# The opening of an attention and experts kernel: batch 0's moments and the first norm's columns first, clearing and constants in the next step

**Profile.** The page is one execution under the profiler, slowest core; times in us unless marked ns, Lnnn a source line. Parts: engine busy times, 40 slices in busy tenths (PEclk is TensorE's granted clock), DMA queues, the critical chain, the costliest instruction groups (busy, mean ns, idle before and its releaser), DMA issues. The chain is left out here.

```text
span 1127.6 us, 24624 instructions
## 1 busy us (share of the span) xinstructions
PE 893.4 (79%) x7421; PEld 823.2 (73%) x7421; DVE 854.7 (76%) x2277; ACT 652.5 (58%) x1377; POOL 666.6 (59%) x874
## 2 busy tenths in 40 slices
PE   3377999999999999987204777999999999665662
PEld 3256888888888888876203667999999999665662
DVE  7254788888888888885304888999999988458887
ACT  1244677777777777655103666777788877422220
POOL 6321225666666666757740567777777777634544
PEclk9978999999999999998556999999999999888887
DMA  4297889989989999943229886666666664278984
GB/s 128 36 105 93 118 123 157 183 182 182 182 175 183 182 181 181 176 139 120 106 94 327 284 288 212 180 196 195 195 193 198 194 190 129 95 280 304 308 284 171
DMA packets 148739, 204.40 MB, mean 181 GB/s; under 512 B 19859, under 2 KB 125565, under 8 KB 148608
## 3 DMA queue, kind: packets, MB, share of 16 engines
q1 hardware_dynamic: 122848, 147.47, 55.3%
q0 software_dynamic: 21408, 51.18, 15.3%
q10 hardware_dynamic: 4352, 4.20, 1.1%
HBM read 96.52 MB, written 80.80 MB: 157 GB/s over the span
## 5 line engine op out<-in xcount | busy, mean ns | idle before, releaser
L1116 POOL DMA_INDIRECT yk_scratch<-y_sb,iw x254 | 265.2, 1044 | 126.6 <-ACT y_sb L1174 63.0
L1374 PE MATMUL ps_gu<-x_hi,gu_s 128*96 128x256 f32 x1272 | 274.9, 301 | 52.2 <-DVE act L1355 42.6
L1374 PEld LDWEIGHTS ps_gu<-x_hi,gu_s 128*96 128x96 f32 x1272 | 196.0, 172 | 54.9 <-issue 39.0
L305 POOL DMA_INDIRECT xs_scratch<-rows,slot_u x192 | 193.0, 1005 | 59.4 <-issue 54.6
L597 DVE TENSOR_REDUCE mx<-ps 128x2 f32<-128x512 f32 x256 | 174.9, 684 | 70.3 <-PE ps L826 67.7
L454 ACT ACTIVATE pt<-ps 128x512 f32<-128x512 f32 x256 | 153.1, 608 | 83.9 <-PE ps L840 78.6
L1374 PE MATMUL ps_gu<-x_lo,gu_s 128*96 128x256 f32 x636 | 185.8, 292 | 0.0
L838 PE MATMUL ps<-q_st,k_st 128*128 128x256 f32 x512 | 139.9, 296 | 8.4 <-ACT pt L454 7.7
L840 PE MATMUL ps<-nmx,sel 128*128 128x256 f32 x512 | 133.2, 282 | 0.0
L1374 PE MATMUL ps_y<-wd_s,a_hi 96*128 96x256 f32 x636 | 122.5, 286 | 6.2 <-DVE a_lo L1358 5.1
L826 PE MATMUL ps<-k_st,q_st 128*128 128x256 f32 x512 | 115.8, 308 | 7.0 <-DVE mx L597 4.6
(11 more groups left out here) (197 smaller groups left out, 2090.3 us busy)
## 6 DMA issues: line engine op xcount, KB each, us to landing
xin<-xs_scratch SPq DMA_DIRECT2D x127, 264.0 KB
wres<-yk_scratch SPq DMA_DIRECT2D x16, 1536.0 KB, 6.8
wres<-in_wall SPq DMA_DIRECT2D x7, 1280.0 KB, 7.1
xs_scratch<-padt SPq DMA_DIRECT2D x33, 264.0 KB, 4.1
q_st<-qk_hi SPq DMA_DIRECT2D x64, 128.0 KB
k_st<-qk_hi SPq DMA_DIRECT2D x64, 128.0 KB
q_st<-qk_lo SPq DMA_DIRECT2D x64, 128.0 KB
k_st<-qk_lo SPq DMA_DIRECT2D x64, 128.0 KB
```

The lines of the kernel that those rows point to most:

```text
L305: g.indirect_dma_start(out=xs_dram, out_offset=bass.IndirectOffsetOnAxis(ap=slot_u[:, n.p, j, k:k + 1], axis=0), in_=rows[:, n.p, j, k], i ...
L1116: g.indirect_dma_start(out=yk_dram, out_offset=bass.IndirectOffsetOnAxis(ap=iw[:, c % IB, i, 0:1], axis=0), in_=y_sb[:, c % YB, i], in_off ...
L1374: ins = t.matmul(out, a, b, start=start and i == 0, stop=stop and i == len(terms) - 1)
```

**Old kernel.**

- time, median of 3 runs: 1132.63 us (1131.4 to 1137.47)
- profiled execution, its own time: 1129.36 us
- its span in the trace: 1127.6 us
- TensorE (PE) busy: 893.4 us, 79%
- VectorE (DVE) busy: 854.7 us, 76%
- ScalarE (ACT) busy: 652.5 us, 58%
- GpSimd (POOL) busy: 666.6 us, 59%
- TensorE busy in 0-10, 10-20, 20-30 us: 0.72, 9.67, 0.00 us
- TensorE busy in 30-40, 40-50, 50-60 us: 1.54, 6.85, 1.88 us
- TensorE busy in 100-130, 130-160 us: 28.81, 28.95 us

**Reference program.**

```python
mod = (_silu(L0_c) @ L0_wmod).reshape(L0_c.shape[0], 6, 1, -1)
sa, ca, ga, sb, cb, gb = (mod[:, 0], mod[:, 1], mod[:, 2], mod[:, 3], mod[:, 4], mod[:, 5])
ga = (2 * (ga >= 0) - 1) * jnp.maximum(jnp.abs(ga), 0.25)
gb = (2 * (gb >= 0) - 1) * jnp.maximum(jnp.abs(gb), 0.25)
h = _layernorm(x, axis=-1) * (1 + ca) + sa
x = x + ga * _L0_attn_ref(h, ...)      # q, k (rotated), v, softmax over 256 keys, output projection
h = _layernorm(x, axis=-1) * (1 + cb) + sb
x = x + gb * _L0_ffn_ref(h, ...)       # sigmoid gate, top 6 of 32 experts, shared expert
```

**Modification.** The modulation is cut in two: the first norm's 4 of 12 column groups (16 matmuls of 48) are loaded, multiplied and evacuated in step 0, the other 8 in step 1. In VectorE's list batch 0's moments come first; silu, rotation, the first columns, the weight split and the biases follow in step 0; the fill of v_aug, the other columns, the clearing of the stacks and the routing base follow in step 1, after batch 1's moments. GpSimd's constants move to the end of step 1, the selector is built from a small tile and widened by one copy, and of `rows` only the last 8 of 264 columns are cleared. ScalarE's Sin and the transposed modulation move into the steps. The loads are reordered: first columns, small vectors, weights, other columns.

```diff
 # SyncE
-            sp.dma_start(wmod_sb, wmod.rearrange("(k p) n -> p k n", p=P)).then_inc(s["mod_loaded"], 16)
-            for i, w in enumerate((wqT, wkT, wvT, woT)):
-                sp.dma_start(w_raw[:, i], w.rearrange("(k p) n -> p k n", p=P)).then_inc(s["w_loaded"], 16)
+            wmod_cols = wmod.rearrange("(k p) n -> p k n", p=P)
+            sp.dma_start(wmod_sb[:, :, 0:NORM1 * P], wmod_cols[:, :, 0:NORM1 * P]).then_inc(s["mod1_loaded"], 16)
...
+            for i, w in enumerate((wqT, wkT, wvT, woT)):
+                sp.dma_start(w_raw[:, i], w.rearrange("(k p) n -> p k n", p=P)).then_inc(s["w_loaded"], 16)
+            sp.dma_start(wmod_sb[:, :, NORM1 * P:6 * D], wmod_cols[:, :, NORM1 * P:6 * D]).then_inc(s["mod2_loaded"], 16)
 # GpSimd
-            g.memset(rows[:], 0.0).then_inc(s["rows_set"], 1)
+            def constants():
+                g.tensor_copy(sel[:], sel_f[:].unsqueeze(2).broadcast_to([P, MG, P])).then_inc(s["sel_set"], 1)
...
+                g.memset(rows[:, :, :, :, D:RW], 0.0).then_inc(s["rows_set"], 1)
...
+                if m.n == 1:
+                    constants()
 # ScalarE
+                    if first(m) and i == 14:
+                        act.wait_ge(s["rot_step"], 6)
+                        a.activation(trig[:], rot[:], ACT.Sin).then_inc(s["trig_done"], 1)
 # VectorE
-            for st in (q_st, k_st):
-                v.memset(st[64:P].bitcast(F32), 0.0).then_inc(s["rest_zero"], 1)
-            v.memset(v_aug[:], 1.0).then_inc(s["v_ones"], 1)
...
-                        if first(m):
-                            modulation()
+                    if first(m) and h == 7:
+                        silu()
+                        rotation()
+                        modulation1()
+                        weights()
+                        trigonometry()
+                    if m.n == 1 and h == 7:
+                        v.memset(v_aug[:], 1.0).then_inc(s["v_ones"], 1)
+                        modulation2()
+                        for st in (q_st, k_st):
+                            v.memset(st[64:P].bitcast(F32), 0.0).then_inc(s["rest_zero"], 1)
...
 # TensorE
-            for j in range(12):
-                for k in range(KD):
-                    ins = t.matmul(pm[:, j * B:(j + 1) * B], wmod_sb[:, k, j * P:(j + 1) * P], cT_sb[:, k],
-                                   start=k == 0, stop=k == KD - 1)
-            ins.then_inc(s["mod_ready"], 1)
+            pe.wait_ge(s["mod1_loaded"], 16)
+            modulate(0, NORM1).then_inc(s["mod_ready"], 1)
...
+                    if m.n == 1 and i == 2:
+                        pe.wait_ge(s["mod2_loaded"], 16)
+                        pe.wait_ge(s["mod_done"], 1)
+                        modulate(NORM1, 12).then_inc(s["mod_ready"], 1)
```

More of the change, by code:

```diff
@@ L38 @@
 ROUND = 12582912.0
+NORM1 = 4
 STACK_AT = (((0, 32), (16, 48)), ((0, 16), (32, 48)))
@@ L141, in attention @@
         rows = sb("rows", [P, 2, TT, TOPK, RW])
-        sel_f = rows.rearrange("p a t k c -> p (a t k c)")[:, 0:MG * P].rearrange("p (h c) -> p h c", h=MG)
+        sel_f = sb("sel_f", [P, MG])
         wmod_sb = pt.rearrange("p a b c -> p (a b c)")[:, 0:KD * 6 * D].rearrange("p (k n) -> p k n", k=KD)
@@ L173, in attention @@
         ps_m = [ctx.enter_context(nc.psum_tensor(f"ps_m{i}", [P, 2, 256], F32)) for i in range(3)]
-        names = """c_loaded mod_loaded w_loaded b_loaded ident_zero ident_done iota_int iota_done
-            c_exp_done silu_c mod_ready mod_done mod_step rot_step trig_done wsplit bias_done sel_step
+        names = """c_loaded mod1_loaded mod2_loaded w_loaded b_loaded late_loaded ident_zero ident_done iota_done
+            silu_c mod_ready mod_done mod_step rot_step trig_done wsplit bias_done sel_step
             sel_set nmx_set rest_zero consts_stored v_ones moments_set
@@ L207, in _ @@
             sp.dma_start(rot[:, 1], helix).then_inc(s["b_loaded"], 16)
[L208 to L214, removed]
+            for i, w in enumerate((wqT, wkT, wvT, woT)):
+                sp.dma_start(w_raw[:, i], w.rearrange("(k p) n -> p k n", p=P)).then_inc(s["w_loaded"], 16)
+            sp.dma_start(wmod_sb[:, :, NORM1 * P:6 * D], wmod_cols[:, :, NORM1 * P:6 * D]).then_inc(s["mod2_loaded"], 16)
+            sp.dma_start(bv_row[:], bv.partition_broadcast(P)).then_inc(s["late_loaded"], 16)
+            sp.dma_start(gw[:], gate_w.rearrange("(k p) e -> p k e", p=P)).then_inc(s["late_loaded"], 16)
             def step(n0, n1, n2, n3, n4, n5, n6, m):
                 if m.n == 2:
+                    sp.wait_ge(s["pad_set"], 2)
+                    sp.dma_start(xs_dram[E * ER:E * ER + SB].rearrange("(i q) c -> q i c", q=P),
+                                 padt[:].unsqueeze(1).broadcast_to([P, TT, RW]))\
+                        .then_inc(s["consts_stored"], 16)
                     sp.wait_ge(s["modT_done"], 1)
@@ L271, in _ @@
                             pattern=[[-1, P]], channel_multiplier=1).then_inc(s["ident_done"], 1)
-            g.iota(iota_i[:], pattern=[[1, E]], base=0, channel_multiplier=0).then_inc(s["iota_int"], 1)
-            pool.wait_ge(s["iota_int"], 1)
+            g.iota(iota_i[:], pattern=[[1, E]], base=0, channel_multiplier=0).then_inc(s["iota_done"], 1)
+            pool.wait_ge(s["iota_done"], 1)
             g.memset(nm[:], 0.0).then_inc(s["nmx_set"], 1)
@@ L281, in _ @@
                 g.affine_select(out=sel_f[:], in_=sel_f[:], compare_op=ALU.not_equal, fill=1.0, base=-low,
-                                pattern=[[-1, MG], [0, P]], channel_multiplier=1).then_inc(s["sel_step"], 1)
-            pool.wait_ge(s["sel_step"], len(lows) + 1)
-            g.tensor_copy(sel[:], sel_f[:]).then_inc(s["sel_set"], 1)
+                                pattern=[[-1, MG]], channel_multiplier=1).then_inc(s["sel_step"], 1)
             g.tensor_copy(iota[:], iota_i[:]).then_inc(s["iota_done"], 1)
[L286 to L293, removed]
-            g.memset(rows[:], 0.0).then_inc(s["rows_set"], 1)
-            pool.wait_ge(s["rows_set"], 1)
+            def constants():
+                pool.wait_ge(s["sel_step"], len(lows) + 1)
+                g.tensor_copy(sel[:], sel_f[:].unsqueeze(2).broadcast_to([P, MG, P])).then_inc(s["sel_set"], 1)
+                g.memset(padt[:], 0.0).then_inc(s["pad_set"], 1)
+                pool.wait_ge(s["pad_set"], 1)
+                g.memset(padt[:, IDC:IDC + 1], 1.0).then_inc(s["pad_set"], 1)
+                g.memset(all_m[:], 1.0).then_inc(s["masks_set"], 1)
+                pool.wait_ge(s["masks_set"], 1)
+                g.affine_select(out=before_m[:], in_=all_m[:], compare_op=ALU.is_gt, fill=0.0, base=0,
+                                pattern=[[1, P]], channel_multiplier=-1).then_inc(s["masks_set"], 1)
+                g.memset(rows[:, :, :, :, D:RW], 0.0).then_inc(s["rows_set"], 1)
+                pool.wait_ge(s["rows_set"], 1)
             def scatter(n, tiles):
@@ L366, in _ @@
             act.wait_ge(s["c_loaded"], 16)
-            a.activation(c_exp[:], cT_sb[:], ACT.Exp, scale=-1.0).then_inc(s["c_exp_done"], 1)
-            act.wait_ge(s["rot_step"], 6)
-            a.activation(trig[:], rot[:], ACT.Sin).then_inc(s["trig_done"], 1)
+            a.activation(c_exp[:], cT_sb[:], ACT.Exp, scale=-1.0).then_inc(s["silu_c"], 1)
             def affine(out, bank, scales, shifts):
@@ L378, in step @@
             def step(n0, n1, n2, n3, n4, n5, n6, m):
[L379 to L382, removed]
                 if n5:
@@ L406, in step @@
                         act.wait_ge(s["zT_ready"], n0.done())
-                        ge(act, s["mod_done"], 2)
+                        ge(act, s["mod_done"], 1)
                         ge(act, s["h1_lo_ready"], n0.n)
@@ L413, in step @@
                             .then_inc(s["h1_ready"], 1)
+                    if first(m) and i == 14:
+                        act.wait_ge(s["rot_step"], 6)
+                        a.activation(trig[:], rot[:], ACT.Sin).then_inc(s["trig_done"], 1)
+                    if m.n == 1 and i == 14:
+                        act.wait_ge(s["modT_ready"], 1)
+                        a.activation(modT[:], ps1[1][0:B * 6].rearrange("p a c -> p (a c)")[:, 0:P], ACT.Copy)\
+                            .then_inc(s["modT_done"], 1)
                     if n4 and i == 3:
                         act.wait_ge(s["att_ready"], n4.done())
+                        ge(act, s["mod_done"], 3)
                         ge(act, s["attT_ready"], n4.n)
@@ L478, in _ @@
-            v.memset(v_aug[:], 1.0).then_inc(s["v_ones"], 1)
-            v.memset(mv[:], 1.0).then_inc(s["moments_set"], 1)
[L482 to L511, removed]
@@ L512, in modulation @@
-            def modulation():
-                dve.wait_ge(s["mod_ready"], 1)
[L515 to L522, removed]
+            v.memset(mv[:], 1.0).then_inc(s["moments_set"], 1)
@@ new lines, in silu, with rotation @@
+            def silu():
+                dve.wait_ge(s["silu_c"], 1)
```

(86 more changed lines are left out.)

**Effect.** New time over old: 0.9842, so faster.

The changed kernel takes 1116.6 us (median of 4 runs, 1111.75 to 1118.67). The kernel before, run beside it, takes 1134.87 us (4 runs, 1131.4 to 1137.47). The ratio is 0.9842, with a 95% interval of 0.9817 to 0.9867: about 18 us faster.

The account below looks back on a forecast made before the run. The prediction took the opening as a serial chain behind VectorE's clearing: stack loads 25 us earlier, first scores 10 us, second evacuation 15 us. Counting on 14.5 us of that, it forecast 1118 us, range 1112 to 1124.

Parts of the forecast that it names:

- VectorE's clearing as what holds the opening: Opening: a chain behind VectorE's clearing of two score stacks, ending near 23 us, so batch 0's moments start at 30.27 us.
- the same 11.5 us from moments to projection: Batch 0's chain: 11.5 us from moments to first projection, as before the change, so the projection comes near 16.5 us.
- the estimate of 5 us: Start of the changed kernel: batch 0's moments start when the input lands, at an estimated 5 us.
- Not all of the 25 us is kept: Before the first scores: stack loads come 25 us earlier, but the clearings end near 48 us; scores 10 us earlier.
- The size of what is kept: Second batch's evacuation: near 53 us, 15 us earlier, with 14.5 us counted on.
- the 32 moved matmuls: TensorE, ahead of the clearings: the other 32 modulation matmuls take 6.9 us, to about 28 us.
- The rest of the modulation: Between the 32 matmuls and the clearings: about 3 us, following their end at about 28 us.
- the 8.5 us from one clearing to the next: VectorE's two stack clearings: 8.5 us from one start to the next, so they end near 48 us.
- The 4.5 us that the prediction put between first scores and second evacuation: Opening: first scores near 48.5 us, second batch's evacuation near 53 us, the loads having ended at about 43 us.
- A shorter opening shows one for one at the end: From the second batch's evacuation on the steps are full, so a shorter opening should show one for one.
- The strongest way to be slower: Late modulation columns, or clearings slowed by GpSimd's constants, start scores after 63 us: 1138 us; chance of slower 0.03.
- the count of 14.5 us: End of the kernel: 14.5 us kept, most of the second batch's evacuation coming 15 us earlier.

**Why the prediction was right, and where it was off.**

**The main cause.** The kernel became about 18 us faster (1134.87 to 1116.6 us) because the chain of batch 0 — moments, GpSimd's reciprocal deviation, first projection, loads of q's and k's parts into the score stacks — starts when the input lands instead of behind the setup of three engines: the first projection at 16.86 us instead of 41.76 us. The second batch's evacuation then comes 18.57 us earlier, and the last score of the attention 19.44 us earlier; this last distance to the kernel before is called the lead below. Putting one part back at a time shows that all three engines' lists held the chain: with GpSimd's constants and the whole clearing of rows back in front the kernel took 1130.48 us, with VectorE's clearing of the stacks and its fill of v_aug back in front 1123.45 us, with all 48 modulation matmuls and their loads back in front 1121.28 us. The losses, about 13.9, 6.9 and 4.7 us, add up to more than the gain, which fits parts that hold the same chain. What the moments' place ahead of VectorE's other setup, the order of the remaining loads and ScalarE's later Sin bring by themselves was not measured.

**VectorE's clearing as what holds the opening: the step that was incomplete.** The prediction read the opening as a chain behind VectorE's clearing, and named no other hold. With that clearing and the fill of v_aug alone moved out of the front of the kernel before, it gained 7 us (1126.75 us, a lead of 5.0 us), not the whole: VectorE then waited 8.64 us for counters that GpSimd makes, and 5.30 us beside GpSimd's clearing of rows. With that clearing of rows cut to its last 8 columns as well, it took 1122.37 us, a lead of 9.4 us. So GpSimd's list was a second hold, and the larger one when put back alone: it ended near 20.7 us in the kernel before, and the reciprocal deviation, which GpSimd computes behind it, could not come sooner even with the moments done. The prediction charged the changed kernel the same 11.5 us from moments to projection as before, which holds nearly, and only because the change shortens GpSimd's list as well. Measured: 13.3 us (3.59 to 16.86 us). The 1.8 us more stand in one step: GpSimd's low part of the normalised input, h_lo, took 3.07 us while VectorE split the weights, where the kernel before, in its timeline of 40 to 42 us, has that split long behind it:

```profile
40.35 1.26 POOL L354 TENSOR_TENSOR h_lo<-h,h_hi 128x512 fp32r<-128x512 f32 x1 [4.41 <-ACT h_hi L374]
```

Moments 1.4 us earlier than the estimate of 5 us made up for most of it, by luck: the projection came at 16.86 us, for 16.5 us forecast.

**Not all of the 25 us is kept, since the clearing lands in front of the first scores: right.** The first projection and the stack loads come 24.9 us earlier, but TensorE waits 14.22 us for VectorE's clearing of k_st, the second of the two stacks, and the second batch's projection stands behind these scores in its list. With k_st cleared by GpSimd instead, the first scores came at 36.18 us instead of 45.62 us, the second evacuation 8.4 us earlier, and the kernel took 1108.04 us. The lead grew from 19.4 to 26.7 us.

**The size of what is kept: too small.** The prediction put the clearing's end near 48 us, the second evacuation near 53 us, and counted 14.5 us of lead. The clearing ended at 45.56 us (38.68 and 6.88 us) and the evacuation came at 49.77 us, 3.2 us before the forecast. The mis-sized term is the 32 moved matmuls, which brings 2.05 us of this: priced at 6.9 us and an end near 28 us, they took 4.45 us and ended at 25.95 us, 139 ns each, where the 16 in front took 223 ns each (3.57 us). The stretches of the changed kernel (PE, PEld, DVE, ACT, POOL busy us, granted TensorE clock, DMA share, GB/s), the 16 in front first:

```profile
6.15:9.72 3.57, 3.56 (x16) 3.45 (x16) 1.01 (x6) 0.45 (x1) 2.14 (x11) 1.00 1.00 305
21.50:24.10 2.60, 2.60 (x27) 2.60 (x25) 0.00 (x0) 2.13 (x5) 1.80 (x3) 1.00 0.28 73
24.10:25.90 1.80, 1.80 (x11) 1.80 (x10) 0.00 (x0) 0.00 (x0) 1.59 (x5) 0.51 0.88 125
```

In the last 1.8 us the granted clock is 0.51, near the 1.2 GHz level, and the median of the moved matmuls there lasts 374 ns; in the 2.6 us before it is 1.00 (2.4 GHz), and the median is 263 ns. The 16 in front last 374 ns each too, though the profile shows 1.00 for them: by their length they ran at the pace of the lower level, and the granted clock alone does not tell them from the moved ones. TensorE's timeline shows where the pace rises, within the projection's matmuls, after it had been busy without a break from 16.86 us on:

```profile
20.41 0.41 PE L835 MATMUL ps_m<-h_lo,w_hi 128*128 128x256 f32 x1
20.63 0.32 PE L835 MATMUL ps_m<-h_hi,w_lo 128*128 128x256 f32 x1
20.79 0.28 PE L835 MATMUL ps_m<-h_hi,w_hi 128*128 128x256 f32 x1
```

The moved matmuls stand right behind these, so most of them ran at the faster pace. The price of 6.9 us was taken from the kernel before, whose 48 matmuls took 10.39 us, 216 ns each. The rest of the modulation ended at 28.37 us, for about 31 us; the 8.5 us from one clearing to the next held exactly (30.14 to 38.68 us). The 4.5 us that the prediction put between first scores and second evacuation, without a row for them, measured 4.15 us (45.62 to 49.77 us), and what ended that wait was TensorE's projection.

**A shorter opening shows one for one at the end: right, within about 2 us.** The changed kernel is ahead by 18.57 us at the second evacuation, by 19.44 us at the attention's last score and by 19.23 us at the experts' first copy, and its time is 18.3 us shorter. In the six kernels with one or two parts moved the medians follow the lead within about 2 us: 26.7 us of lead and 25.7 us in time, 13.2 and 12.5, 9.4 and 11.3, 9.2 and 10.3, 5.0 and 7.0, 4.5 and 3.2.

**The strongest way to be slower did not come.** The prediction feared that the other modulation columns land late or that GpSimd's constants slow the clearings. The columns were there in time, since TensorE went from the projections straight on to them at 21.50 us. The clearings took the same 6.88 us each as before, though GpSimd's constants (34.44 to 36.6 us) ran beside the first of them.

**The time.** Predicted 1118 us in 1112 to 1124; measured 1116.6 us. That the number came so near is in part luck: the count of 14.5 us, too small by some 4 us, was taken off a median (1132.63 us) that was 2.2 us below the later one.

**What to carry to other kernels.**

In a serial opening, list what each engine must finish before the first unit of the main loop, not the one engine whose long rows stand out: here a chain that crosses three engines had a hold on each, and moving VectorE's clearing alone gave 7 of 18 us. Put setup that only a later step needs into that later step, and then look again at what the first wait of that step is, since the moved work can become the next hold (14.2 us here). When a pipeline has a fill, follow one anchor per step through it: the lead at the second step (18.57 us) was nearly the lead at the end of the attention (19.44 us).

**What the runs showed of the hardware.**

A long GpSimd memset stopped VectorE's tensor-scalar operations until it ended. Beside a GpSimd memset of 5.39 us that ended at 20.67 us, a VectorE tensor-scalar on 128 x 4 float32 elements took 5.30 us and ended at 20.69 us. With the memset cut to 0.27 us the same operation took 0.18 us. With k_st cleared by GpSimd, another VectorE tensor-scalar took 5.53 us and ended 0.02 us after a GpSimd memset of 6.92 us, while a tensor-tensor on 128 x 4 elements (0.16 us) and the batch-norm operations just ahead of it, beside the same memset, took no longer than elsewhere. VectorE's own memsets were not stopped: clearing k_st took 6.88 us in the kernel before beside the same 5.37 us GpSimd memset, as it did alone.

The Trainium skill, page "SBUF — State Buffer", section "Who interferes with whom", states that a VectorE instruction in a two-port mode, which copies, casts and tensor-scalar operations can enter, and a GpSimd instruction exclude each other for the whole instruction, and that a VectorE instruction with at most one SBUF input outside those modes does not contend. The traces agree: 5.30 us and 5.53 us for the tensor-scalar operations, 6.88 us unchanged for the memsets.

Two tensor-tensor operations held each other too. GpSimd's h_lo took 1.26 us alone, 1.44 us where VectorE's split of the weights overlapped its first 0.3 us, and 3.07 us where it overlapped the first 1.95 us; in the last case a VectorE operation on 128 x 2 elements, begun before h_lo ended, took 1.22 us, where it took 0.16 us with k_st cleared by GpSimd, and ended 0.02 us after h_lo. No run varied this overlap by itself.

A memset's busy time is not its price here. The two clearings are shown with 6.88 us each, but start 8.54 us apart wherever VectorE makes both, with 1.66 us in front of the second for which the profile shows no wait; the price in a serial list is the distance between starts.
